# Moving the first feed-forward stage into the attention loops of a two-batch transformer kernel

**Profiler page.** The page is one execution under the profiler, slowest core; times in us unless marked ns, Lnnn a source line. Parts: engine busy times, 40 slices in busy tenths (PEclk is TensorE's granted clock), DMA queues, the critical chain, the costliest instruction groups (busy, mean ns, idle before and its releaser), DMA issues.

```text
span 704.7 us, 11081 instructions
## 1 busy us (share of the span) xinstructions
PE 617.2 (88%) x4211; PEld 248.5 (35%) x4211; DVE 440.1 (62%) x533; ACT 452.5 (64%) x807; POOL 330.4 (47%) x341
## 2 busy tenths in 40 slices
PE   8798899999999999998886899885989788798996
PEld 6353322322222222222243345431533333343442
DVE  2676757676767676740157657665696577468674
ACT  4564657576767676767444656566767876875774
POOL 3174577778777878787800044001243233233342
PEclk9999999999999999999986999996999999999999
DMA  8213071000000000000030000003306004302501
GB/s 199 56 46 91 1 160 23 2 1 1 1 2 1 2 2 1 1 2 0 1 120 0 0 2 2 3 0 126 115 1 227 14 0 131 110 1 82 174 16 30
DMA packets 21460, 30.79 MB, mean 44 GB/s; under 512 B 4592, under 2 KB 9312, under 8 KB 21024
## 3 DMA queue, kind: packets, MB, share of 16 engines
q1 hardware_dynamic: 21408, 30.09, 15.0%
HBM read 22.55 MB, written 1.18 MB: 34 GB/s over the span
## 4 chain that ended last, share of the span: by engine, by line
PE 54%; DVE 23%; ACT 12%; issue 7%; POOL 3%; DMA 1%; POOLq 0%; ACTq 0%; DVEq 0%
DVE part_max L1476 8%; PE bank L723 7%; PE stT L996 6%; PE bankY L739 6%; PE bank L1011 6%; PE bankM L756 4%; PE stT L690 3%; DVE hid L1780 3%; PE stT L694 3%; DVE part_max L1471 2%; POOL hidh L530 2%; ACT probs L1130 2%; ACT hT L1130 2%; ACT hidh L1330 2%; DVE row_max L1483 1%
## 5 line engine op out<-in xcount | busy, mean ns | idle before, releaser
L1476 DVE TENSOR_REDUCE part_max<-stT 128x4 f32<-128x2048 f32 (+2 forms) x80 | 147.7, 1863 | 72.4 <-PE stT L690 46.6
L530 POOL TENSOR_TENSOR hidh<-hid,hidh 128x1024 f16<-128x1024 f32 x32 | 72.7, 2270 | 182.2 <-ACT hidh L1330 182.2
L1130 ACT ACTIVATE probs<-bank 128x512 f32<-128x512 f32 (+2 forms) x256 | 112.6, 494 | 58.3 <-PE bank L723 56.4
L1011 PE MATMUL bank<-hidh,w2h 128*128 128x512 f16 x384 | 96.4, 388 | 19.0 <-POOL hidh L530 12.7
L723 PE MATMUL bank<-q_st,lat 97*128 97x512 f16 (+3 forms) x384 | 104.2, 336 | 7.1 <-ACT probs L1130 2.1
L996 PE MATMUL stT<-xnh,w1h 128*128 128x512 f16 x384 | 96.9, 390 | 7.1 <-DVE hid L1780 7.1
L1325 ACT ACTIVATE stT<-stT 128x1024 f32<-128x1024 f32 x64 | 64.3, 1006 | 29.4 <-PE stT L996 29.2
L495 POOL TENSOR_TENSOR probs<-probs 128x768 f32<-128x768 f32 (+1 forms) x32 | 67.1, 2098 | 23.2 <-PE bankY L739 23.2
L1330 ACT ACTIVATE hidh<-hid 128x1024 f16<-128x1024 f32 x64 | 66.9, 1045 | 7.0 <-DVE hid L1780 7.0
L723 PEld LDWEIGHTS bank<-q_st,lat 97*128 97x128 f16 x384 | 29.2, 97 | 117.6 <-ACT probs L1130 65.6
L1780 DVE TENSOR_TENSOR hid<-stT,w 128x1024 f32<-128x1024 f32 x32 | 39.1, 1224 | 50.0 <-ACT stT L1325 45.1
(11 more groups left out here) (287 smaller groups left out, 901.5 us busy)
## 6 DMA issues: line engine op xcount, KB each, us to landing
w<-cw_rows SPq DMA_DIRECT2D x32, 256.0 KB, 4.8
cb<-cw_rows SPq DMA_DIRECT2D x32, 256.0 KB, 5.4
q_st<-xc SPq DMA_DIRECT2D x8, 256.0 KB, 5.1
w<-in_w SPq DMA_DIRECT2D x2, 1024.0 KB, 5.7
x_rows<-in_x SPq DMA_DIRECT2D x4, 256.0 KB, 4.6
q_st<-q_hi SPq DMA_DIRECT2D x16, 64.0 KB, 2.0
q_st<-q_hi SPq DMA_DIRECT2D x8, 128.0 KB, 2.4
q_st<-sq SPq DMA_DIRECT2D x4, 256.0 KB, 5.2
```

Source lines behind the costliest of these rows:

```text
L530: pool.tensor_tensor(hidh[:, u % HH, 1, :], hid[:, u % HB, :], hidh[:, u % HH, 0, :], ALU.subtract)\
L1011: m = mm(bank[q % 2][:], w2h[:, wp, at:at + P], hidh[:, u % HH, hp, f * CH:(f + 1) * CH], start=(e == 0 and n == 0), stop=(e == E1 - 1 and ...
L1130: A(probs_of(t)[:, j, 0:width], bank[e % 2][:, 0:width], ACT.Exp).then_inc(S["exp_done"], 1)
L1476: last = V.tensor_reduce(part_max[:, :, u:u + 1], heads_max[:, :, at:at + width], AX.X, ALU.max)
```

**Timings so far.**

| | before |
|---|---|
| median of 3 runs | 703.95 us (703.7 to 710.74) |
| profiled execution: time, span | 706.37 us, 704.7 us |
| TensorE busy | 617.2 us (88%) |
| VectorE / ScalarE / GpSimd busy | 440.1 / 452.5 / 330.4 us |
| mean granted TensorE clock | 0.961 |

**Reference program.**

```python
h = layernorm(x) * (1 + ca) + sa
x = x + ga * causal_attention(h)            # 16 heads, latent keys of 32
h = layernorm(x) * (1 + cb) + sb            # "norm 1" of the kernel
x = x + gb * ffn0(h)                        # below
h = layernorm(x) * (1 + ca1) + sa1          # "norm 2"
x = x + ga1 * window_attention(roll(h))     # windows of 64, shift 32, 8 heads
h = layernorm(x) * (1 + cb1) + sb1
x = x + gb1 * moe(h)                        # 2 loops of rmsnorm, routing, 8 experts

def ffn0(x):                                # 6 experts of rank 16, top 2
    gate = softmax(x @ router_W.T + router_b)
    w = top2(gate); w = w / (w.sum() + 1e-6)
    return x @ base_W.T + base_b + shared(x) + sum_e w[e] * routed_e(x)
```

**Change tried.** Batch 0's norm 1, routing, feed-forward and norm 2 are issued in steps 81 to 93 of the causal loop, on the four PSUM banks that the bursts used; batch 1's are issued in slots 0 to 14 of the window stage, whose two halves of eight windows now stand seven slots apart (26 slots in place of 19). Batch 0's q and k products are issued right after the causal loop, and batch 0's routing for the experts moves from behind the windows into slots 20 to 23. All of these are done for two chunks at a time in place of four. The high and low parts of the expert weights are split in slots 4 to 7 and 11 to 14. Three tiles change their order in SBUF, so that the tiles of the feed-forward lie over ones that are no longer read.

```diff
+FFN0_AT = SUB * (NG - 1) - 3
+GAP = 7
+SLOTS_W = NT + GAP + 3
...
         def window(j, delay):
             i = j - delay
-            return (i, i % 2) if 0 <= i < NT else None
+            i = i if i < NT // 2 else max(i - GAP, NT // 2 - 1 if i < NT // 2 + GAP else 0)
+            return (i, i % 2) if 0 <= i < NT and (i < NT // 2) == (j - delay < NT // 2) else None
...
# TensorE, in the loop over the steps of the causal attention
+                if t == FFN0_AT:
+                    pe.wait_ge(S["x_updated"], NG // 2)
+                    ffn_mean(1, 0)
+                    ffn_mean(1, 1)
+                if t == FFN0_AT + 1:
+                    ffn_var(1, 0)
+                    ffn_var(1, 1)
+                if t == FFN0_AT + 3:
+                    ffn_logits(0)
+                if t == FFN0_AT + 6:
+                    turn_routes(0)
+                    turn_routes(1)
+                if t == FFN0_AT + 7:
+                    low(0)
+                    low(1)
+                if t == FFN0_AT + 8:
+                    ffn_product(0)
+                    ffn_product(1)
+                if t == FFN0_AT + 9:
+                    ffn_mean(2, 0)
+                    ffn_mean(2, 1)
+                if t == FFN0_AT + 10:
+                    ffn_var(2, 0)
+                    ffn_var(2, 1)
+                if t == STEPS:
+                    project(NG - 2)
-            project(NG - 2)
             project(NG - 1)
-            pe.wait_ge(S["x_updated"], NG)
-            norm(1, lambda e, c: None, True)
...
-            norm(2, lambda e, c: e.wait_ge(W["x_ffn"], c + 1), True)
...
+            qk_products(0)
+            qk_products(1)
+            pe.wait_ge(S["x_updated"], NG - 1)
             for j in range(SLOTS_W):
...
+                if j == 0:
+                    pe.wait_ge(S["x_updated"], NG)
+                    ffn_mean(1, 2)
+                    ffn_mean(1, 3)
+                if j == 2:
+                    ffn_var(1, 2)
+                    ffn_var(1, 3)
+                if j == 4:
+                    ffn_logits(1)
+                if j == 7:
+                    turn_routes(2)
+                    turn_routes(3)
+                if j == 8:
+                    low(2)
+                    low(3)
+                if j == 9:
+                    ffn_product(2)
+                    ffn_product(3)
+                if j == 11:
+                    ffn_mean(2, 2)
+                    ffn_mean(2, 3)
+                if j == 12:
+                    ffn_var(2, 2)
+                    ffn_var(2, 3)
+                if j == 14:
+                    qk_products(2)
+                    qk_products(3)
                 if j == TAIL_AT:
                     out_product(0)
                     out_product(1)
...
+                if j == TAIL_AT + 9:
+                    logits(0, 0)
...
+            def ffn_mean(k, c):
+                if k == 2:
+                    pe.wait_ge(W["x_ffn"], c + 1)
+                mm(bank_a(c), mean_w[:], xT[:, c * CH:(c + 1) * CH], start=True, stop=True).then_inc(N["mean"], 1)
+            def ffn_product(c):
+                pe.wait_ge(W["wxT_ready"], c + 1)
+                pe.wait_ge(W["low_ready"], c + 1)
+                mm(bank_a(c), bwT[:], h_ffn(c), start=True, stop=False)
+                mm(bank_a(c), up[:], lowr[:, c % 2, :], start=False, stop=True).then_inc(W["ffn_product"], 1)
+            def qk_products(c):
+                pe.wait_ge(N["h"], norm_count(2, "h", c // 2 * 2 + 2))
+                mm(qk_bank(c, 0), wqkv[:, 0:D], hT[:, c * CH:(c + 1) * CH], start=True, stop=True)\
+                    .then_inc(W["q_product"], 1)
+                mm(qk_bank(c, 1), wqkv[:, D:2 * D], hT[:, c * CH:(c + 1) * CH], start=True, stop=True)\
                     .then_inc(W["k_product"], 1)
...
# VectorE, in the loop over the slots of the windows
+                if j == 5:
+                    route_ffn(1, 0)
+                if j == 6:
+                    route_ffn(1, 1)
...
+                if j == 11:
+                    weights_low(0)
+                    centre_ffn(2, 2)
+                    centre_ffn(2, 3)
...
+                if j == TAIL_AT + 9:
+                    route(0, 0, 0)
+                    xn_low(0, 0)
+                if j == TAIL_AT + 10:
+                    route(0, 0, 1)
+                    xn_low(0, 1)
+                if j == TAIL_AT + 11:
+                    route(0, 0, 2)
+                    route(0, 0, 3)
+                if j == TAIL_AT + 12:
+                    route(0, 0, 4)
             add_attention(2)
             add_attention(3)
-            xn_low(0, 0)
-            xn_low(0, 1)
             centre_chunk(2)
             centre_chunk(3)
-            route(0, 0, 0)
-            route(0, 0, 1)
             modulate(2)
             modulate(3)
-            route(0, 0, 2)
-            route(0, 0, 3)
-            route(0, 0, 4)
             rms(0, 2)
             rms(0, 3)
```

More of the change, by code:

```diff
@@ L94 @@
 Q_LOTS = [(0, 1), (1, 2), (2, GR), (GR, NG)]
-FFN_NORMS = [(n, c) for ns, h in (((3, 4), 0), ((3, 4), 1), ((5,), 0), ((5,), 1)) for n in ns
-             for c in (2 * h, 2 * h + 1)]
+NORMS = [(0, c) for c in range(NC)] \
+    + [(k, c) for h in range(B) for k in (1, 2) for c in (2 * h, 2 * h + 1)] \
+    + [(k, c) for h in range(B) for k in (3, 4) for c in (2 * h, 2 * h + 1)] + [(5, c) for c in range(NC)]
+NORM_STEPS = {"mean": (1, 2, 3), "centred": (0, 1, 2, 3), "scaled": (0, 1, 2, 3), "h": (0, 1, 2, 3)}
 UNITS = 2 * NC * E1
@@ L282, in norm_count @@
         def norm_count(k, name, v):
-            if k >= 3 and name in ("squared", "var", "ln", "rstd"):
-                return NC * 3 + FFN_NORMS.index((k, v - 1)) + 1
-            return NC * (k - (name == "mean")) + (2 if name == "h" and k == 3 else 0) + v
+            upto = [n for n in NORMS[:NORMS.index((k, v - 1)) + 1] if n[0] in NORM_STEPS.get(name, range(6))]
+            return sum(len(shifted_pieces(c)) if name == "h" and n == 2 else 1 for n, c in upto)
         def next_half(u):
@@ L338, in sum_pieces, with h_ffn, root_of, bank_a @@
             return a[:, :, qb - qa:CH - qa], b[:, :, 0:CH - qb]
-        h2_count = sum(len(shifted_pieces(c)) for c in range(NC))
+        def h_ffn(c):
+            return sq[:, L + c * CH:L + (c + 1) * CH] if c < 2 else hT[:, c * CH:(c + 1) * CH]
+        def root_of(c):
+            return xc[:, L + c * CH:L + (c + 1) * CH] if c < 2 else rstd[:, c * CH:(c + 1) * CH]
+        def bank_a(c):
+            return quad[c] if c < 2 else bank[c % 2][:]
+        def bank_b(c):
+            return quad[2 + c] if c < 2 else bank[c % 2][:]
+        def qk_bank(c, n):
+            return quad[2 + n] if c % 2 else bank[n][:]
         kT = sq
@@ L586, in _ @@
             var_in(3)
[L588 to L607, removed]
             pe.wait_ge(S["qk_ready"], 1)
@@ L758, in sums, with ffn_var, ffn_logits, turn_routes @@
                 m.then_inc(S["ones_done"], 1)
+            def ffn_mean(k, c):
+                if k == 2:
+                    pe.wait_ge(W["x_ffn"], c + 1)
+                mm(bank_a(c), mean_w[:], xT[:, c * CH:(c + 1) * CH], start=True, stop=True).then_inc(N["mean"], 1)
+            def ffn_var(k, c):
+                pe.wait_ge(N["squared"], norm_count(k, "squared", c + 1))
+                mm(bank_b(c), mean_w[:], sq[:, c * CH:(c + 1) * CH], start=True, stop=True).then_inc(N["var"], 1)
+            def ffn_logits(b):
+                pe.wait_ge(W["small_loaded"], 16 * 12)
+                for c in (2 * b, 2 * b + 1):
+                    pe.wait_ge(N["h"], norm_count(1, "h", c + 1))
+                    for i in range(4):
+                        n = c % 2 * 4 + i
+                        m = mm(bank_a(2 * b)[:, n * E0:(n + 1) * E0], h_ffn(c)[:, i * P:(i + 1) * P], rw[:],
+                               start=True, stop=True)
+                m.then_inc(W["logits"], 1)
+            def turn_routes(c):
+                pe.wait_ge(W["weights_ready"], c // 2 + 1)
+                for i in range(4):
+                    m = pe.transpose(bank_a(c)[0:NR, i * P:(i + 1) * P], wx[:, 4 * c + i, :], identf[:])
+                m.then_inc(W["wx_turned"], 1)
+            def low(c):
+                if c >= 2:
+                    pe.wait_ge(W["wxT_ready"], c + 1)
+                mm(bank_b(c)[0:NR, :], downT[:], h_ffn(c), start=True, stop=True).then_inc(W["low_product"], 1)
+            def ffn_product(c):
+                pe.wait_ge(W["wxT_ready"], c + 1)
+                pe.wait_ge(W["low_ready"], c + 1)
+                mm(bank_a(c), bwT[:], h_ffn(c), start=True, stop=False)
+                mm(bank_a(c), up[:], lowr[:, c % 2, :], start=False, stop=True).then_inc(W["ffn_product"], 1)
             for m in range(PRE):
@@ L820, in _ @@
[L820 to L834, removed]
@@ L927, in var, with logits @@
                 mm(to, mean_w[:], sq[:, c * CH:(c + 1) * CH], start=True, stop=True).then_inc(N["var"], 1)
[L929 to L934, removed]
```

(188 more changed lines are left out.)

265 lines of the change are left out of this document (110 added, 155 removed).

**Forecast.** The prediction saw the feed-forward stage as one dependent chain, then windows at TensorE's pace. Its terms, -46 + 14 + 29 - 8 = -11 us, were taken as -15, giving 689 us, range 676 to 700.

**Outcome.** New time over old: 1.0138, so slower.

The changed kernel takes 716.02 us (713.16 to 718.04, 4 runs) against 704.25 us before on the same chip: ratio 1.0138, 95% interval 1.0087 to 1.0189. It is slower; 689 us was forecast. TensorE is busy for 628.0 us (617.2 before) and its mean granted clock in the profiled execution is 0.945 (0.961).

The account below looks back on a forecast made before the run.

Parts of the forecast that it names:

- The first windows: Between attention and windows: batch 0 reaches its windows about 4 us after attention, so some 46 us go.
- The loop: Last attention group: about 16 us TensorE and some 10 us ScalarE work, about 3 in 20 idle; 14 us longer.
- The window stage: Windows, 55.7 us before: chain of about 25 us in seven slots, then 29 and 31; 85 in all, 29 more.
- The second half: Window stage: the other eight windows, with batch 0's norms and routing inserted, take about 31 us.
- The tail: Before the first expert weighting, 24.3 us: loses batch 0's routing, keeps batch 1's two norms; about 16, so 8 less.
- The last 4 us of the forecast: Whole kernel: inserted work fills idle TensorE time better than counted, so -15 us taken in place of -11.
- The way to the slow side: Two score banks make TensorE and ScalarE wait in turn: loop 26 us longer, gap another 10, about 712 us; slower 0.09.

**Why the prediction was wrong.**

The main cause, outright: the attention loop grew by 25.6 us where the prediction allowed 14. The prediction put VectorE's inserted work there at nothing, as VectorE had been busy for 1.44 of 20 us, and priced TensorE's at 0.86 us a product, the time of one at full clock. But in that same stretch GpSimd was busy for 17.00 of 20 us, and TensorE, whose queue is worked off in order, had to wait for VectorE operations that ran beside GpSimd's or stood in the routing chain. With batch 0's addition to x read from PSUM in place of SBUF and nothing else changed, GpSimd no longer held it: the loop was 6.5 us shorter and the kernel took 710.72 in place of 716.02 us. With batch 0's choice of the top two experts also left out, and its router products made wide (two of 512 columns in place of eight of 6), the loop was another 4.4 us shorter and the kernel, at 703.58 us, level with the one before the change (ratio 0.9967); part of that last gain lies in the stages behind the loop.

The sums of the change: it takes 46.7 us out of the path and puts 25.6 us into the attention loop and 34.7 us into the windows, 60.3 together, where the forecast had 14 and 29, so 43. The chain that was taken out is one for all four chunks; as two halves in series it costs 35.4 and 39.6 us, 75 in place of 46.7 (batch 0's q and k products, 3.9 us, are in none of these). Those are the stretches measured with batch 0's half put behind the loop, where the kernel took 726.11 us, and with batch 1's put ahead of the windows, where it took 730.01 us. So a half costs far more than half of the whole. Two reasons can be read from the traces, and no run parts them: waits do not halve (TensorE waited 6.4 us for the routing weights of two chunks, 5.3 us for those of four), and the granted clock was lower (0.77 and 0.75 in the stretches with the halves, 0.83 with the whole). The overlap hides about 10.5 us of the first half and 11.5 us of the second, less than the 28 us that splitting added.

Point by point:

- The first windows were to come 46 us sooner after attention: right, 46.7 us (50.6 to 3.9).
- The loop was to grow by 14 us, from 16 us of TensorE work of which some would fit into idle time: the step that failed most, 25.6 us. The TensorE work was sized rightly. In an execution at nearly full clock (0.97 over the loop), with the addition in PSUM and the choice of the top two left out, TensorE was busy for 58.6 us against 42.4 before the change, 16.2 more, and the loop was 15.7 us longer. What was left out is VectorE's side, 6.4 us of work that became 25.7, and the clock, 0.84 over the loop in place of 1.00:
  - VectorE's additions with both operands in SBUF ended only after GpSimd's pair sums. TensorE waited behind them, its clock fell, and the next scores stood behind its wait. With those two additions read from PSUM alone the loop fell from 76.0 to 69.5 us.
  - The remaining 4.4 us (69.5 to 65.1) went to a half-clock stretch of some 12 us after the narrow router products or, where that stretch was missing or short, to a wait of TensorE for the routing chain on VectorE. Wide products alone won nothing: the clock stayed full, TensorE waited 3.1 us for the routing weights, and the kernel took 717.79 us. With the choice of the top two left out and the additions read from PSUM, the kernel took 703.58 us with wide products and 710.57 with narrow ones. The loop of 65.1 us is thus one without part of the routing, which the kernel needs: that it comes near the forecast's 14 us does not mean that 14 us could be had.
- The window stage was to grow by 29 us: 34.7. Up to the first scores of batch 1's windows it was as forecast (385.2 to 439.7 us, 54.5 us against 54). The second half, put at 31 us, took 35.5. VectorE is busy for 26.5 of these 35.5 us, with batch 0's routing for the experts between the window operations, and TensorE for 29.0. What sets the pace there stays open; no run took any of it away.
- The tail was to lose 8 us: 6.6.
- The expert stage was left out of the sum: 3.5 us longer with the same instructions, at a mean granted clock of 0.95 in place of 0.97. Why the clock falls there was not tried.
- The last 4 us of the forecast, credited to idle TensorE time "better than I can count", rested on no row. They were not there: TensorE was idle for 8.0 us in the loop before and for 7.4 us in the execution at nearly full clock.
- The way to the slow side that was named (loop 26 us longer, gap 10 more, 712 us) had the loop right in size, by luck. Its reason was that ScalarE and TensorE would wait in turn on two score banks; TensorE's waits for ScalarE at the score products in fact fell from 3.2 to 2.0 us. VectorE, GpSimd and the clock did it.

Of the 27 us between forecast and measurement, the loop is thus 11.6, the windows 5.7, the 4 us without a row, the expert stage 3.5, the tail 1.4 and the stretch ahead of the loop 1.1, less 0.7 us by which the first windows came sooner than forecast.

What the slowdown was not: the overlap itself. Each half taken out of its place and put in series made the kernel slower, by about 10 and 14 us (8.5 and 12.4 by the differences to the kernel before that ran beside each). In the second case part of the price is a longer tail, since batch 0's expert routing then ended behind the last window.

**To carry to other kernels.**

Before a latency-bound chain is split in two to overlap each part with other work, price each part as a chain of its own: here two halves cost 35.4 and 39.6 us in series where the whole had cost 46.7, counted alike. When VectorE work is moved next to GpSimd work, look for operations whose operands all lie in SBUF, and leave one in PSUM where that is free; two such held operations on an in-order engine's path cost 6.5 us here. An engine that is nearly idle in a stretch is no proof that work there is free: look at what the engine next to it does, and who waits for the result. It may also help to put a product that must wait for another engine later in its queue, since what stands behind it waits as well; no run here tried that.

**What was not expected of the hardware.**

VectorE operations with their tensor operands in SBUF did not get done beside GpSimd's additions here, they ended only once those had ended: two additions took 5.18 us beside two GpSimd additions of 5.10 together, and 1.41 us when one operand lay in PSUM. Even an operation on 128x8 elements took 1.82 us, to the end of a GpSimd addition of 1.80 (0.17 us with none beside it). The Trainium skill, "SBUF — State Buffer", section "SBUF: two separate sides", says that VectorE and GpSimd share a port pair by an exclusive lock held for the whole instruction, against VectorE operations with two SBUF inputs or in a two-port mode. For the additions the traces agree; whether the operation on 128x8 elements, which has one SBUF input, ran in such a mode, no trace here shows.

The clock after the narrow products was half in the change's profiled execution (0.50 from 321 to 333 us), low for some 4 us in another kernel's with the same loop, and full in a third's with the same products and less VectorE work. Over 10 runs each, both with the addition in PSUM and batch 0's choice of the top two left out, the kernel with narrow products spread over 703.6 to 712.2 us at mean clocks of 0.951 to 0.968, and the one with wide products over 702.4 to 706.1 at 0.966 to 0.970. So the half clock belongs to some executions and not to all, and a single trace can show either. That the narrow products bring it about is likely from these twenty runs; why they do so in some executions alone was not tried.
